# The front of an attention kernel: another order for its four projections, its copies and its loads

**Profile.** How to read it: one execution, slowest core, us unless ns; L and a number is a source line. 1 busy time by engine, 2 the same in 40 slices (tenths; PEclk the granted TensorE clock), 3 DMA queues, 4 the chain that set the end, 5 groups by cost and what they waited for, 6 DMA issues and landing times. The chain is left out here.

```text
span 980.3 us, 22363 instructions; the slowest of 8 cores (966.4 to 980.3 us)
## 1 busy us (share of the span) xinstructions
PE 833.7 (85%) x8460; PEld 348.4 (36%) x8460; DVE 708.6 (72%) x1698; ACT 638.8 (65%) x817; POOL 463.3 (47%) x538
## 2 busy tenths in 40 slices
PE   3885799999999999999986584869999999998862
PEld 1552433333333333333223442323343444332441
DVE  3755977888888888888555868497778788872296
ACT  1345789999999999999882233324556665667411
POOL 7236958787878787876682101380111122122100
PEclk9898889999999999999999776657889999999876
DMA  7579894594936353540504204315216312302021
GB/s 170 45 210 203 201 139 88 99 139 93 149 82 98 91 90 96 80 95 8 144 5 136 90 1 108 81 20 124 36 23 155 56 34 27 55 15 62 14 90 43
DMA packets 70651, 85.65 MB, mean 87 GB/s; under 512 B 22914, under 2 KB 43442, under 8 KB 70319
## 3 DMA queue, kind: packets, MB, share of 16 engines
q1 hardware_dynamic: 66383, 80.54, 40.8%
q10 hardware_dynamic: 3664, 3.41, 1.1%
q0 software_dynamic: 496, 0.26, 0.1%
HBM read 60.82 MB, written 22.09 MB: 85 GB/s over the span
## 5 line engine op out<-in xcount | busy, mean ns | idle before, releaser
L1383 POOL TENSOR_TENSOR Anear<-Agates,tabs 128x484 f32<-128x484 f32 (+2 forms) x256 | 240.7, 944 | 83.2 <-DVE Asc L1549 79.5
L1456 ACT ACTIVATE Aprob<-Asc 128x1024 f32<-128x1024 f32 x256 | 260.9, 1020 | 8.4 <-DVE Asc L1549 6.9
L1549 DVE TENSOR_TENSOR Asc<-Asc,Anear 128x484 f32<-128x484 f32 (+2 forms) x256 | 156.3, 611 | 85.7 <-PE Asc L1614 84.5
L1456 ACT ACTIVATE Cprob<-Csc 128x1024 f32<-128x1024 f32 (+4 forms) x176 | 150.1, 871 | 88.0 <-PE Csc L1606 87.8
L1747 PE MATMUL Aop<-Aprob,values 128*17 128x256 f32 (+2 forms) x2048 | 158.4, 385 | 3.0 <-ACT Aprob L1456 1.3
L1487 DVE CUSTOM_DVE_ANT_0 Aabove<-Amp,Aabove 128x512 f32<-128x512 f32 x230 | 157.2, 684 | 2.7 <-PE Amp L1623 1.7
L1433 ACT ACTIVATE Aabove<-Amp 128x512 f32<-128x512 f32 x230 | 137.6, 598 | 24.7 <-PE Amp L1623 12.0
L1352 POOL TENSOR_SCALAR_AFFINE_SELECT Cprob<-Cprob 128x512 f32<-128x512 f32 x64 | 40.8, 637 | 208.7 <-ACT Cprob L1456 208.6
L1499 DVE TENSOR_REDUCE Cmx<-Cmp 128x1 f32<-128x512 f32 (+2 forms) x164 | 108.1, 686 | 30.1 <-PE Cmp L1704 14.7
L1614 PE MATMUL Asc<-AQA,AKA 115*128 115x512 bf16 (+9 forms) x440 | 97.5, 325 | 4.5 <-ACT Aprob L1456 4.5
L1747 PE MATMUL Cop<-Cprob,next_v 128*17 128x128 f32 (+1 forms) x1728 | 96.5, 323 | 1.5 <-POOL Cprob L1352 1.1
(11 more groups left out here) (276 smaller groups left out, 1221.3 us busy)
## 6 DMA issues: line engine op xcount, KB each, us to landing
Agates<-gate SPq DMA_DIRECT2D x16, 1024.0 KB, 7.3
AQA<-q SPq DMA_DIRECT2D x35, 128.0 KB
o<-group_out SPq DMA_DIRECT2D x64, 64.0 KB, 2.2
item<-o SPq DMA_DIRECT2D x4, 1024.0 KB, 5.3
tabs<-skew SPq DMA_DIRECT2D x32, 121.0 KB, 5.9
AKA<-k SPq DMA_DIRECT2D x30, 128.0 KB
CQA<-q SPq DMA_DIRECT2D x30, 128.0 KB
q<-parts SPq DMA_DIRECT2D x4, 768.0 KB, 4.1
```

Source lines behind the costliest of these rows:

```text
L1383: pool.tensor_tensor(near[:, u % 2, 0:hi - lo], gates[:, g, lo:hi], tabs[:, hg * G + g, place], ALU.mult).then_inc(s_prod, 1)
L1456: act.activation(prob[:, j % 2, heads[0]:heads[-1] + 1, lo:], score_view(u, heads, lo), ACT.Exp).then_inc(s_exp, 1)
L1549: vec.tensor_tensor(sc[:, u % 2, lo:hi], sc[:, u % 2, lo:hi], near[:, u % 2, 0:hi - lo], ALU.add).then_inc(s_near, 1)
```

**Old kernel.**

- median of 3 runs (lowest to highest): 996.13 us (983.25 to 1038.01)
- the profiled execution's own time: 982.05 us
- its span; spans of the 8 cores: 980.3 us; 966.4 to 980.3 us
- busy PE, DVE, ACT, POOL: 85%, 72%, 65%, 47% of the span
- first DMA issued by SyncE: at 0.81 us
- value projection of item 0 starts, of item 1 starts: at 28.05 us, at 60.43 us
- last key part of item 1 stored (issue): at 92.91 us
- first DVE instruction of the attention: at 96.08 us
- first matmul of the attention: at 97.42 us

**Reference program.**

```python
# _L0_attn_a_ref, the first attention, on the layer norm of x: (16, 1024, 256), 16 heads of 16
q = split_heads(hidden_states @ Wq.T + bq)
k = split_heads(hidden_states @ Wk.T + bk)
v = split_heads(hidden_states @ Wv.T + bv)
pos_bias = jnp.transpose(rel_embed[buckets], (2, 0, 1))
proj = ghs @ gru_W.T + gru_b
gates = jax.nn.sigmoid(proj.reshape(B, H, N, 2, 4).sum(-1))
gate_out = gate_a * (gate_b * gru_const - 1.0) + 2.0
scores = jnp.einsum('bhid,bhjd->bhij', q, k) * scale + gate_out * pos_bias[None]
out = jnp.einsum('bhij,bhjd->bhid', jax.nn.softmax(scores, axis=-1), v)
# then: residual, layer norm, int8 matmul, the causal attention, residual, int8 matmul
```

**Modification.** The second and the third of the four projections change places: first half of the queries, first half of the keys, second half of the queries, second half of the keys (`ORDER`; `PLACE` is its inverse). Semaphores and buffers now count by place. DVE copies its half of the turned tokens of item 0 ahead of the statistics of item 1, and that of item 1 ahead of the fourth rest; ACT copies its half of item 1 ahead of the fourth first part. `attention_weights` stands ahead of `table_differences`, and `far_bias` moves from ahead of item 0 to behind its second last part. On SyncE both tables of the first head group are loaded right after the strips are stored; the loads of the first group's queries and keys wait for the first halves only and stand ahead of the stores of the second halves.

```diff
+    ORDER = (0, KE, 1, KE + 1)
+    PLACE = [ORDER.index(j) for j in range(QK)]
-                    for j in range(KE):
-                        sp.wait_ge(s_qk_out[j], 16)
+                    sp.wait_ge(s_qk_out[0], 16)
...
-                    wait_gates_stored(sp, 0)
+                    sp.dma_start(keys[GT_ROW:GT_ROW + 6], far_rows[:, 0:G, :]).then_inc(landed, 16)
+
+                def load_first_gates():
+
+                    wait_gates_stored(sp, 0)
                     sp.dma_start(queries[GT_ROW:GT_ROW + 6], g1[0, :, 0:G, :]).then_inc(landed, 16)
-                    sp.dma_start(keys[GT_ROW:GT_ROW + 6], far_rows[:, 0:G, :]).then_inc(landed, 16)
...
-                    for m in range(KE):
-                        sp.wait_ge(s_qk_out[KE + m], 16)
-                        sp.wait_ge(s_kd_out[m], 16)
+                    sp.wait_ge(s_qk_out[KE], 16)
...
+                    sp.wait_ge(s_kd_out[0], 16)
...
                 def store_qk(b, j):
-                    sp.wait_ge(s_cut, QK * b + j + 1)
+                    sp.wait_ge(s_cut, QK * b + PLACE[j] + 1)
...
                 store_strips()
+                sp.wait_ge(s_strip, 80)
+                load_table(sp, 0, 0)
+                load_table(sp, 1, 0)
                 sp.wait_ge(s_w, W_SCALE)
                 sp.dma_start(rs_row.rearrange("(t p) -> p t", p=P), wscale[:, 0, :],
                              allow_slow_non_contiguous=True).then_inc(s_rs, 16)
+                assert B == 2
+                swap_gates(0)
+                store_qk(0, 0)
                 sp.wait_ge(s_tv, TAB_FAR)
                 sp.dma_start(far_rows.rearrange("s h n -> (s h) n"), far_wide[:]).then_inc(s_far_out, 16)
-                assert B == 2
-                store_qk(0, 0)
-                swap_gates(0)
+                store_qk(0, KE)
+                store_differences(0, 0)
+                load_first_rows()
+                store_gates(0)
+                load_first_queries()
+                load_first_keys()
                 store_qk(0, 1)
-                sp.wait_ge(s_strip, 80)
-                load_table(sp, 0, 0)
-                store_differences(0, 0)
-                store_gates(0)
-                store_qk(0, 2)
+                load_first_gates()
                 store_differences(0, 1)
-                store_qk(0, 3)
-                load_first_queries()
-                load_first_rows()
-                load_first_keys()
+                store_qk(0, KE + 1)
                 sp.wait_ge(s_rs, 16)
                 sp.dma_start(rs[:], rs_row.rearrange("(o n) -> o n", o=1).broadcast_to([P, E])).then_inc(s_rs_in, 16)
                 swap_gates(1)
                 store_qk(1, 0)
+                store_qk(1, KE)
+                store_differences(1, 0)
                 store_qk(1, 1)
-                load_table(sp, 1, 0)
-                store_differences(1, 0)
-                store_qk(1, 2)
                 store_differences(1, 1)
-                store_qk(1, 3)
+                store_qk(1, KE + 1)
                 store_gates(1)
                 sp.wait_ge(s_rs_in, 16)
 
@@ -560,9 +563,9 @@
                 def key_differences(b, m):
 
                     turn = KD * (KE * b + m)
-                    pool.wait_ge(s_ev, QK * b + KE + m + 1)
+                    pool.wait_ge(s_ev, QK * b + PLACE[KE + m] + 1)
                     wait_past(pool, s_kd, turn)
...
+                    pair = full[:, PLACE[KE + m] % 2].rearrange("p (c k) -> p c k", k=2)
...
                 def far_bias():
 
                     v.wait_ge(far_in, 16 * 13)
-                    step(v.memset(zero[:], 0.0), s_tv)
+                    step(v.memset(far_wide[:], 0.0), s_tv)
...
-                    step(v.tensor_scalar(far_wide[:], zero[:], far[:, 7:8], None, ALU.add), s_tv)
+                    step(v.tensor_scalar(far_wide[:], far_wide[:], far[:, 7:8], None, ALU.add), s_tv)
...
+                def low_part(b, at):
+                    v.wait_ge(s_high, QK * b + at + 1)
+                    v.tensor_tensor(rest[:, at % 2], full[:, at % 2], parts[:, ORDER[at], 0, :], ALU.subtract).then_inc(s_rest, 1)
...
                 statistics(0)
                 table_operand()
                 normalise(0)
+                attention_weights()
                 table_differences()
-                attention_weights()
+                copy_turned(0)
                 if B > 1:
                     statistics(1)
-                copy_turned(0)
                 quantise_weights()
-                far_bias()
                 for b in range(B):
                     copy_v(b, 1)
                     copy_v(b, 0)
@@ -747,12 +749,13 @@
                     last_part(b, 0)
                     last_part(b, 1)
                     if b == 0:
+                        far_bias()
                         v.wait_ge(s_wt, 1)
                         v.tensor_copy(qw[:], wt_ps).then_inc(s_qw, 1)
                     low_part(b, 2)
-                    low_part(b, 3)
                     if b + 1 < B:
                         copy_turned(b + 1)
+                    low_part(b, 3)
                     last_part(b, 2)
                     last_part(b, 3)
...
-                def high_part(b, j):
+                def high_part(b, at):
+                    j = ORDER[at]
...
-                        wait_past(act, s_kd, KD * (KE * (b - 1) + j) + 1 if b > 0 else 0)
+                    act.wait_ge(s_qk, QK * b + at + 1)
+
+                    wait_past(act, s_cut, QK * b + at - 1)
+                    if at % 2:
+                        before = KE * b + at // 2
+                        wait_past(act, s_kd, KD * (before - 1) + 1 if before > 0 else 0)
                     wait_past(act, s_qk_out[j], 16 * b)
-                    act.activation(full[:, j % 2, :], qp[:, j % 2, :], ACT.Identity, bias=bqk[:, w, j % KE:j % KE + 1],
+                    act.activation(full[:, at % 2, :], qp[:, at % 2, :], ACT.Identity, bias=bqk[:, w, j % KE:j % KE + 1],
...
@@ -825,9 +830,8 @@
                     high_part(b, 2)
                     if b + 1 < B:
                         copy_gates(b)
+                        copy_turned(b + 1)
                     high_part(b, 3)
-                    if b + 1 < B:
-                        copy_turned(b + 1)
                     middle_part(b, 2)
                     middle_part(b, 3)
                     if b + 1 == B:
@@ -870,14 +874,14 @@
...
-                def project_qk(b, j):
+                def project_qk(b, at):
 
                     pe.wait_ge(s_vt, 2 * b + 1)
-                    wait_past(pe, s_ev, QK * b + j - 1)
-                    w, m = j // KE, j % KE
+                    wait_past(pe, s_ev, QK * b + at - 1)
+                    w, m = ORDER[at] // KE, ORDER[at] % KE
                     for c in range(2):
                         for k in range(KE):
-                            i = pe.matmul(qp[:, j % 2, c * BANK:(c + 1) * BANK], wqk[:, w, k, m * P:(m + 1) * P],
+                            i = pe.matmul(qp[:, at % 2, c * BANK:(c + 1) * BANK], wqk[:, w, k, m * P:(m + 1) * P],
```

More of the change, by code:

```diff
@@ L357, in front_a @@
         rest = sb("rest", [P, 2, N], F32)
-        zero = rest[0:6 * H, 0]
         row_plain = rest[0:H, 1, 0:RELW]
@@ L562, in key_differences @@
                     turn = KD * (KE * b + m)
-                    pool.wait_ge(s_ev, QK * b + KE + m + 1)
+                    pool.wait_ge(s_ev, QK * b + PLACE[KE + m] + 1)
                     wait_past(pool, s_kd, turn)
-                    pair = full[:, m].rearrange("p (c k) -> p c k", k=2)
+                    pair = full[:, PLACE[KE + m] % 2].rearrange("p (c k) -> p c k", k=2)
                     pool.tensor_tensor(diff[:], pair[:, :, 1], pair[:, :, 0], ALU.subtract).then_inc(s_kd, 1)
@@ L718, in copy_v, with last_part @@
                                     ALU.add).then_inc(s_vt, 1)
[L720 to L726, removed]
+                def low_part(b, at):
+                    v.wait_ge(s_high, QK * b + at + 1)
+                    v.tensor_tensor(rest[:, at % 2], full[:, at % 2], parts[:, ORDER[at], 0, :], ALU.subtract).then_inc(s_rest, 1)
+                def last_part(b, at):
+                    v.wait_ge(s_mid, QK * b + at + 1)
+                    v.tensor_tensor(parts[:, ORDER[at], 2, :], rest[:, at % 2], parts[:, ORDER[at], 1, :],
                                     ALU.subtract).then_inc(s_cut, 1)
@@ L779, in gate_exp, with middle_part @@
                         i.then_inc(s_ge, 1)
-                def high_part(b, j):
+                def high_part(b, at):
+                    j = ORDER[at]
                     w = j // KE
-                    act.wait_ge(s_qk, QK * b + j + 1)
-                    wait_past(act, s_cut, QK * b + j - 1)
-                    if j < KE:
-                        wait_past(act, s_kd, KD * (KE * (b - 1) + j) + 1 if b > 0 else 0)
+                    act.wait_ge(s_qk, QK * b + at + 1)
[3 more added lines that the diff above has]
```

(8 more changed lines are left out.)

**Effect.** The edit cost 1.4% of the run time.

| | before | changed |
|---|---|---|
| median of all runs | 990.73 us (4 runs) | 1000.02 us (4 runs) |
| lowest, highest | 983.25, 1038.01 us | 998.32, 1034.94 us |
| ratio | | 1.0141, 95% interval 1.0101 to 1.0181 |
| the profiled execution's own time | 982.05 us | 998.32 us |
| spans of the 8 cores | 966.4 to 980.3 us | 980.1 to 996.6 us |

Medians of the cores are taken from the timelines of all eight cores of the profiled execution. The ratio leaves out executions in which the cores of one die ran longer at a lower granted clock, 1038.01 and 1034.94 us among them. It is some 14 us, and 10.1 us of them are there before the attention has done anything.

A forecast was written before the change was run, and what follows sets the result against it. The kernel was taken as bound by a chain through the front, whose end at 94.61 us the attention awaits. The sum 3.3 - 0.4 + 1.2, about 4 of 982 us, gave 978 undisturbed; likeliest median 983, range 973 to 998 us.

The forecast's parts named there:

- Item 0, the copy ahead of the statistics: In item 0, DVE's copy of turned tokens starts near 24.7 us instead of 26.76, ahead of item 1's statistics: 3.3 us gained.
- The far bias later: Behind item 0's second last part, it delays the FFN weights' copy that item 1's turning waits for: 0.4 us lost.
- Item 1, the copy ahead of the fourth rest: In item 1, turning ends at 57.81 us but DVE's copy starts at 59.12; copied first it gains 1.2 us.
- SyncE has slack in the middle: In the front, table loads and reordering stay off the chain; last stores await item 1's last part either way: no cost.
- The strongest way to the other side: Early table loads, some 11.5 us of SyncE issue, delay stores that item 1's buffers await: 994 us; slower by over 2%: 0.03.

**Why the prediction was wrong.**

The prediction was no change, 983 us in a range of 973 to 998, from a gain of about 4 us in a front that the attention waits for. The kernel became slower by 1.4%, and the median of 1000.02 us lies outside the range. The forecast summed three steps on the compute engines and put SyncE's new order at nothing.

- **Item 0, the copy ahead of the statistics, 3.3 us.** Right in mechanism and size: from the end of the turning to the value projection it is 1.4 us instead of 4.7 on the slowest core. A second gain was left out: the projection itself takes 4.12 us instead of 7.04 there, at a granted clock of 1.00; before, it began at 0.50 behind TensorE's longer pause. Over the cores the first exponential of item 0 comes 5.6 us earlier.
- **The far bias later, 0.4 us lost.** This loss doesn't show. The far bias takes 2.3 us of VectorE (3.0 were expected), from 45.1 to 47.4 us on the slowest core, ahead of the copy of the weights. That copy ends at 47.86 us, but the turning of item 1 starts behind a copy by ScalarE that ends at 48.00. What the later far bias did was outside the sum: the far rows that it computes are stored 16 us later, and SyncE waits for them. No run puts the far bias alone back, so what its lateness adds to the loss stays open.
- **Item 1, the copy ahead of the fourth rest, 1.2 us.** Right: the gap between turning and projection fell from 2.6 to 1.4 us. But item 1 keeps only part of item 0's lead: over the cores its turning starts 3.1 us earlier and its first exponential comes 3.0 us earlier. TensorE is idle for 3.5 us before that turning on six of the eight cores (1.5 before on all), and on five the turning takes 3.65 us, at a granted clock of 0.50, instead of 1.94. In the kernel that keeps the compute engines' new order and has SyncE's old one, VectorE ends the front 3.2 us earlier than before.
- **"SyncE has slack in the middle": the step that failed.** The prediction put the table loads and the new order of stores and loads at nothing, as work off the chain, and said that the front's last stores wait for the last part of item 1 in either order. Idle time of SyncE was read as room for other issues. It was not looked at what SyncE's new waits would wait for, and for how long those landings would take with the tables in front. The new program waits for the far rows, which now are stored at 49 us instead of 33 (medians of the cores, like the next figures), before it issues anything else. It stands still for them for 13.6 us; they are issued behind both tables and the first store of queries, and with the tables put back behind the stores it is 4.2 us. The store of the second half of the queries then stands behind 21 more issues and goes out at 74.6 us (51.4 before, when it was the second store), and its landing takes some 14 us more on the slowest core. The last stores don't wait for item 1's last part alone either: with memory of their own for the second halves VectorE is done at 87.2 us, and SyncE's last issue ends at 98.1.
- **The strongest way to the other side** was that the tables push back stores that item 1's buffers wait for, priced at 11.5 us and 994 us. That is what happened. The price by issue time was about right by chance: the tables' issues took 9.6 us on the slowest core, while the loss is standing still for landings, 13.6 us of SyncE's and 14.4 us of ScalarE's. It was named and then not weighed: the range ended at 998 us, below its price on top of the spread of the runs before.

The main cause of the measured slowdown is SyncE's new order of loads and stores. With both parts of it undone and the compute engines' new order kept, the ratio is 1.0010 (0.9971 to 1.0050) instead of 1.0141, and ScalarE waits for no store's landing. The order acts in two ways:

- ScalarE, in item 1, waits for item 0's late stores to release the buffers that it writes: 14.4 us on the median core, none in the kernel before. With memory of their own for those second halves the wait is 0.0 us, VectorE ends 12.6 us earlier and the attention starts 4.2 us earlier than in the changed kernel.
- SyncE's queue ends late by itself. In that same kernel SyncE stands still for 16.6 us for the far rows and then issues for 30 us with hardly a pause (slowest core). The attention starts 6.0 us later than in the kernel before, and the ratio is 1.0051 (1.0031 to 1.0072).

So of the 10.1 us at the start of the attention 4.2 went with the buffers, and 6.0 stayed with the queue. That the ratio fell by 0.009, more than 4.2 us, isn't explained; the two ratios come from different sessions.

Both parts of SyncE's order feed the wait. With only the tables back behind the stores it is 6.9 us and the ratio 1.0035 (0.9993 to 1.0076). With only the stores of the second halves back ahead of the first group's loads it is 2.3 us and the ratio 1.0085 (1.0045 to 1.0125).

The Trainium skill, "DMA: Bandwidth & Descriptors", section "Queues, rings and completion order", says that on each DMA engine the descriptors of one issuing engine are consumed in ring order. The trace agrees in direction: the first store of queries, right behind the tables, takes 17.8 us to land, that of the kernel before 3.7 (slowest core). But the tables' own pieces land within 5.9 us on this core, by about 50, and the stores behind them only at 64 and 67. So order alone doesn't explain it. Nor are the tables alone at fault: with them back behind the stores such stores still take 8 to 13 us, and with SyncE's whole order undone 7 to 11 (medians of each core). Between 50 and 60 us the DMA engines are busy (share 1.19) and move 68 GB/s, and what slows those packets stays open: stores at the same time on all cores is a guess that no run here tests.

The forecast gain of the compute engines is real and lost twice. In the changed kernel it drowns in the waits. With SyncE's order undone, SyncE's own queue ends 4.9 us after VectorE (2.0 before) and the attention starts 0.3 us earlier only. With the f32 table issued by GpSimd instead, it starts at 90.7 us, 2.9 us earlier. The Trainium skill, "DMA: Bandwidth & Descriptors", section "Issuing engines are not separate DMA queues", says that issuing from several engines saves only the sequencer's time; that is the saving here, 2.5 us on SyncE's last issue (91.8 to 89.3 us). The kernel's time, that of the slowest core, shows none of it within the interval, 1.0021 (0.9979 to 1.0063). The fastest cores show it: 964.6 us against 967.3, medians over the executions that the ratio counts.

Of the changed kernel's 14 us, 10.1 are there at the start of the attention. From there to the first group's store of its sums it takes 92.8 us instead of 91.1 (medians of the differences of each core), and the remaining 2 us lie in later stages, where the granted clocks of the two profiled executions differ. On core 0, the fastest of both executions, nearly all of it is early: 12.3 us at the start of the attention, 13.4 at that store and 13.7 at the end. What isn't settled is why the first group takes longer.

**What to carry to other kernels.**

Slack of an in-order issue queue is not room: before a transfer is moved ahead in it, list every landing that the queue and the buffers wait for behind it, and price it by the time to landing (here 4 to 18 us), not by the issue (0.4 us). A queue that has stood still must also work off all that piled up behind it, here for 30 us. A store that releases a buffer can be on the critical path as much as a load; keep it ahead of loads that nobody waits for yet. When compute is made shorter, look whether the issuing engine still ends before it: here it became the end of the stage.

**What the runs showed of the hardware.**

- An issue on SyncE is not of constant cost: with memory of their own for the second halves, at a DMA share of 1.08, the issue of a store took 2 to 4 us instead of 0.4 to 0.6. The share doesn't foretell it: the kernel before issued its last stores in 0.4 to 0.8 us at a share of 1.07.
- The same kind of store, 768 KB of parts, landed after 4.1 us in the kernel before and 15.7 in the changed one (medians). The busy share of the DMA engines doesn't tell throughput: in the changed kernel 1.19 at 68 GB/s from 50 to 60 us, 1.08 at 216 from 80 to 90.
- In several profiled executions two neighbouring cores ran the first attention at a granted clock of 0.81 while the others had 1.00: cores 6 and 7 of the changed kernel, 2, 3, 6 and 7 with SyncE's order undone, 0 and 1 with the f32 table issued by GpSimd. From GpSimd's first product of gates and tables (`Anear`) to the first group's store such a core took 70 to 72 us, the others 64 to 66. The Trainium skill, "TensorE: Matmul & The Clock Gate", section "Part 1: The HAM clock gate", tells of a limiter that takes a whole die to 13/16 of the clock when three of its cores run dense matmuls. The level agrees; here it took pairs of cores and left the other two of the die at 1.00.
